# Deeper buffering in the expert stage of a transformer kernel: eight places for rows, row numbers and results, five sets of weights

## The diff under test

Row numbers and results get eight places instead of four, slot rows eight instead of four, weights five sets instead of three. The new places lie in tiles that the earlier stages are done with (`row`, `out_sb`, `ctxT`, `ctx_o`, `v_x[0]`, the third of `q_st`, the second half of each `X`). Set 4 is loaded once the last attention is through, set 3 once the scatters have landed, behind the slot rows of the first three experts. The waits of VectorE on landed adds (`c_add`) reach four pairs back instead of two.

```diff
--- before.py
+++ after.py
@@ -240,17 +240,21 @@
                  router_mem[:, :, :, :].rearrange("p a b s -> p (a b s)")]
         empty_rows = row[0][:, 0, :]
 
-        NW, NX, NY = 3, 4, 4
+        NW, NX, NY, NID = 5, 8, 8, 8
         WGU = 2 * DT * FH
-        ewgu = [exps_flat[:, i * WGU:(i + 1) * WGU].rearrange("p (u a f) -> p u a f", u=2, a=DT) for i in range(NW)]
-        down_mem = [exps_flat[0:FC, NW * WGU + i * 2 * D:NW * WGU + (i + 1) * 2 * D].rearrange("p (a d) -> p a d", a=2)
-                    for i in range(NW)]
+        ewgu = [[exps_flat[:, (2 * i + u) * DT * FH:(2 * i + u + 1) * DT * FH] for u in range(2)] for i in range(3)]
+        ewgu.append([t[:, :, :].rearrange("p t r -> p (t r)")[:, 0:DT * FH] for t in row])
+        ewgu.append([t[:, 0:DT * FH] for t in (out_sb[:, :, :].rearrange("p g s -> p (g s)"), ctxT[:, :, :].rearrange("p a s -> p (a s)"))])
+        ewgu = [[t.rearrange("p (a f) -> p a f", a=DT) for t in pair] for pair in ewgu]
+        down_flat = [exps_flat[:, 6 * DT * FH + i * 2 * D:6 * DT * FH + (i + 1) * 2 * D] for i in range(3)]
+        down_flat += [ctx_o[:, :, :].rearrange("p t d -> p (t d)"), v_x[0][:, :, :, :].rearrange("p t h r -> p (t h r)")]
+        down_mem = [t[0:FC, 0:2 * D].rearrange("p (a d) -> p a d", a=2) for t in down_flat]
         erow = [t[:, :, :].rearrange("p n s -> p (n s)")[:, i * ROW:(i + 1) * ROW].bitcast(F32)
-                for t in q_st[0:2] for i in range(2)]
-        eid = [sidx[0][:, 0, i:i + 1] for i in range(NX)]
+                for t in q_st for i in range(3)][0:NX]
+        eid = [sidx[0][:, 0, i:i + 1] for i in range(NID)]
         exT = [t[:, i, :].rearrange("p (a t) -> p a t", a=DT) for t in xhat for i in range(2)]
         ehid = [sT_a[:, :, i * P:(i + 1) * P] for i in range(2)]
-        ey = [X[i][:, 0, :] for i in range(NY)]
+        ey = [X[i // 2][:, i % 2, :] for i in range(NY)]
         same = [hid[:, i, 0:P] for i in range(2)]
 
         misc = ps("misc")
@@ -435,22 +439,32 @@
                     if e == 0:
                         sp.wait_ge(t_av, 2 * HALVES)
                         sp.wait_ge(v_w, CHUNKS)
-                        for n in range(NW):
+
+                        def load_expert(n):
                             for u, w in enumerate((wg_in, wu_in)):
-                                sp.e.dma_start(ewgu[n][:, u], w[n].rearrange("(a p) f -> p a f", p=P)).then_inc(
-                                    c_gu[n], 16)
+                                sp.e.dma_start(ewgu[n][u], w[n].rearrange("(a p) f -> p a f", p=P)).then_inc(c_gu[n], 16)
                             sp.e.dma_start(down_mem[n], wd_in[n].rearrange("(a p) d -> p a d", p=FC)).then_inc(
                                 c_down[n], 16)
+
+                        for n in range(3):
+                            load_expert(n)
+                        sp.wait_ge(v_co, HALVES)
+                        sp.wait_ge(p_xc, NB)
+                        sp.wait_ge(a_out, HALVES)
+                        sp.wait_ge(t_out, HALVES)
+                        load_expert(4)
                         for s_ in c_scat:
                             sp.wait_ge(s_, 128 * NB)
                         for n in range(NX):
                             sp.e.dma_start(erow[n], slots_dram[n * CAP:(n + 1) * CAP, :]).then_inc(c_er[n], 16)
+                            if n == 2:
+                                load_expert(3)
                 elif what == "e_gate":
                     e = a[0] + NW
                     if e < NE:
                         sp.wait_ge(t_eg, e - NW + 1)
                         for u, w in enumerate((wg_in, wu_in)):
-                            sp.e.dma_start(ewgu[e % NW][:, u], w[e].rearrange("(a p) f -> p a f", p=P)).then_inc(
+                            sp.e.dma_start(ewgu[e % NW][u], w[e].rearrange("(a p) f -> p a f", p=P)).then_inc(
                                 c_gu[e % NW], 16)
                 elif what == "e_down":
                     e = a[0] + NW
@@ -554,7 +568,7 @@
                     for e in (2 * pair, 2 * pair + 1):
                         pool.wait_ge(v_ey, e + 1)
                         pool.e.indirect_dma_start(
-                            out=out_pad, out_offset=bass.IndirectOffsetOnAxis(ap=eid[e % NX], axis=0), in_=ey[e % NY],
+                            out=out_pad, out_offset=bass.IndirectOffsetOnAxis(ap=eid[e % NID], axis=0), in_=ey[e % NY],
                             in_offset=None, bounds_check=T + 2 * P - 1, oob_is_err=True, compute_op=ALU.add).then_inc(
                                 c_add, 16)
             pool.wait_ge(c_add, 16 * NE)
@@ -988,8 +1002,8 @@
                     low_no, high_no = (erow[e % NX][:, ROW - 1:ROW] for e in (low, high))
                     dve.wait_ge(c_er[low % NX], 16 * (low // NX + 1))
                     dve.wait_ge(c_er[high % NX], 16 * (high // NX + 1))
-                    dve.wait_ge(c_add, 32 * max(0, pair - 1))
-                    dve.e.tensor_copy(eid[high % NX], high_no).then_inc(v_id, 1)
+                    dve.wait_ge(c_add, 32 * max(0, pair - NID // 2 + 1))
+                    dve.e.tensor_copy(eid[high % NID], high_no).then_inc(v_id, 1)
                     dve.e.tensor_tensor(id_step, spare_row, low_no, ALU.subtract).then_inc(*seq.up())
                     dve.wait_ge(t_same, pair + 1)
                     dve.wait_ge(t_dup, pair - 1)
@@ -998,7 +1012,7 @@
                     dve.wait_ge(v_same, pair + 1)
                     dve.e.tensor_reduce(id_flag, same[pair % 2], AX_X, ALU.max).then_inc(*seq.up())
                     dve.wait_ge(v_seq, seq.n)
-                    dve.e.scalar_tensor_tensor(eid[low % NX], id_step, id_flag, low_no, ALU.mult, ALU.add).then_inc(v_id, 1)
+                    dve.e.scalar_tensor_tensor(eid[low % NID], id_step, id_flag, low_no, ALU.mult, ALU.add).then_inc(v_id, 1)
                 elif what == "e_gate":
                     e, = a
                     v = mixp[e % 2][0:FC, :].rearrange("p (u f s) -> p u f s", u=2, f=2)
@@ -1303,7 +1317,7 @@
                             j = 2 * u + f
                             for dt in range(DT):
                                 m = pe.e.matmul(mixp[e % 2][0:FC, j * P:(j + 1) * P],
-                                                ewgu[e % NW][:, u, dt, f * FC:(f + 1) * FC], exT[e % 4][:, dt, :],
+                                                ewgu[e % NW][u][:, dt, f * FC:(f + 1) * FC], exT[e % 4][:, dt, :],
                                                 start=(dt == 0), stop=(dt == DT - 1))
                     m.then_inc(t_eg, 1)
                 elif what == "e_down":
```

## The program it belongs to

```python
x = x + _L0_xattn_ref(_layernorm(x), ctx, ctx, Wq, bq, Wk, bk, Wv, bv, Wo, bo)
x = x + _L0_ffn_ref(_layernorm(x), P_w, U1, U2, U3, W1, W2, b2)
x = x + _L1_xattn_ref(_layernorm(x), ctx, ctx)
x = x + _L1_ffn_ref(_layernorm(x), router_w, w_gate, w_up, w_down, ws_gate_up, ws_down)

# _L1_ffn_ref: E, K, F, C = 64, 8, 192, 128; T = 8192 tokens, D = 256
probs = jax.nn.softmax(x @ router_w.T)
topk_w, topk_ids = jax.lax.top_k(probs, K)              # normalised weights
x_buf = zeros((E * C + 1, D)).at[idx].set(x[tok])       # C slots an expert
g = jnp.einsum('ecd,edf->ecf', xb, w_gate)
u = jnp.einsum('ecd,edf->ecf', xb, w_up)
y = jnp.einsum('ecf,efd->ecd', jax.nn.silu(g) * u, w_down)
routed = segment_sum(y[safe] * flat_w * valid, tok)     # added to each token
out = routed + shared                                   # shared: a dense gated layer
```

## Baseline

| | before |
|---|---|
| median of 3 runs (lowest, highest) | 3064.32 us (3053.79, 3065.41) |
| the profiled execution: time, span | 3047.07 us, 3045.3 us |
| mean granted TensorE clock | 0.961 |
| TensorE, VectorE, GpSimd busy in the whole span | 91%, 73%, 27% |
| the same in 2800 to 2900 us, inside the expert stage | 79%, 33%, 34% |
| first and last scatter-add issued by GpSimd | 2770.33 us, 3041.48 us |

### Its profile

One profiled execution on the slowest core, in us unless ns is written; L12 is line 12 of the kernel. 1 busy time (PEld: TensorE's weight loads), 2 busy tenths in 40 slices (PEclk: granted clock), 3 DMA queues, 4 the chain that ended last, 5 costly groups with the idle time before them and its releaser, 6 DMA issues. The chain is left out here.

```text
span 3045.3 us, 62413 instructions
## 1 busy us (share of the span) xinstructions
PE 2756.7 (91%) x23816; PEld 2300.0 (76%) x23816; DVE 2207.9 (73%) x5944; ACT 1040.1 (34%) x1524; POOL 819.3 (27%) x858
## 2 busy tenths in 40 slices
PE   2599999999999999999999999999999999866777
PEld 1488888888888888888888888888888888635666
DVE  2467888888788888888888888888787887632333
ACT  1223333333333333333333333333333333211111
POOL 1000122222222222222222222222222222334333
PEclk9689999999999999999999999999999999958999
DMA  6512333333322222222222222222222221107887
GB/s 185 175 61 87 97 116 108 95 98 95 94 82 83 79 83 86 85 80 80 76 83 85 80 80 85 80 83 85 76 82 74 85 79 37 50 26 175 198 205 169
DMA packets 334502, 293.87 MB, mean 97 GB/s; under 512 B 60765, under 2 KB 329879, under 8 KB 334204
## 3 DMA queue, kind: packets, MB, share of 16 engines
q1 hardware_dynamic: 300412, 270.71, 29.6%
q0 software_dynamic: 33792, 19.17, 3.6%
HBM read 182.18 MB, written 178.81 MB: 119 GB/s over the span
## 5 line engine op out<-in xcount | busy, mean ns | idle before, releaser
L648 ACT ACTIVATE exps<-second 128x1024 f32<-128x1024 f32 x512 | 525.6, 1027 | 785.6 <-PE second L1130 777.4
L543 POOL DMA_INDIRECT expert_slots<-row,sidx x512 | 508.2, 993 | 793.4 <-PE first L1112 556.3
L1210 PE MATMUL mixp<-w_h,r_part_h 128*128 128x256 f32 x3072 | 670.0, 299 | 39.9 <-DVE hid L901 23.8
L817 DVE TENSOR_REDUCE nm<-first 128x4 f32<-128x1024 f32 x512 | 623.0, 1217 | 99.8 <-PE first L1112 99.6
L1210 PE MATMUL mixp<-w_h,r_part_l 128*128 128x256 f32 x3072 | 610.6, 280 | 0.0
L1210 PE MATMUL mixp<-w_l,r_part_h 128*128 128x256 f32 x3072 | 610.3, 280 | 0.0
L1210 PEld LDWEIGHTS mixp<-w_h,r_part_h 128*128 128x128 f32 x3072 | 468.4, 189 | 97.9 <-DVE hid L901 32.9
L1210 PEld LDWEIGHTS mixp<-w_l,r_part_h 128*128 128x128 f32 x3072 | 469.2, 188 | 0.0
L1210 PEld LDWEIGHTS mixp<-w_h,r_part_l 128*128 128x128 f32 x3072 | 468.9, 188 | 0.0
L901 DVE SCALAR_TENSOR_TENSOR x_mem<-mixp,C,x_mem 128x256 f32<-128x256 f32 x768 | 329.6, 476 | 116.4 <-PE mixp L1210 116.0
L901 DVE SCALAR_TENSOR_TENSOR hid<-mixp,C,hid 128x256 f32<-128x256 f32 x704 | 300.6, 474 | 35.8 <-PE mixp L1210 33.8
(11 more groups left out here) (203 smaller groups left out, 3586.4 us busy)
## 6 DMA issues: line engine op xcount, KB each, us to landing
qst<-q_parts SPq DMA_DIRECT2D x768, 64.0 KB
kst<-k_parts SPq DMA_DIRECT2D x768, 64.0 KB
q_parts<-nat_h SPq DMA_DIRECT2D x64, 256.0 KB, 2.6
q_parts<-nat_l SPq DMA_DIRECT2D x64, 256.0 KB, 3.3
exps<-in_wg SPq DMA_DIRECT2D x64, 192.0 KB, 3.0
exps<-in_wu SPq DMA_DIRECT2D x64, 192.0 KB, 3.9
exps<-in_wd SPq DMA_DIRECT2D x64, 192.0 KB, 4.2
expert_slots<-row SPq DMA_DIRECT2D x8, 1284.0 KB, 11.0
```

The source lines that it names most:

```text
L543: pool.e.indirect_dma_start(out=slots_dram, out_offset=bass.IndirectOffsetOnAxis(ap=sidx[b % 2][:, t, k:k + 1], axis=0), in_=row[b % 2][:, ...
L648: act.e.activation(exps[:, j % NU, :, :, :].rearrange("p k t s -> p (k t s)"), second[:, :, :].rearrange("p k s -> p (k s)"), ACT.Exp, sca ...
L817: dve.e.tensor_reduce(nm[u % 2][:, :, 2 * j:2 * j + 2].rearrange("p t k -> p k t"), first[:, :, :].rearrange("p k (t s) -> p k t s", t=TIL ...
L1210: m = pe.e.matmul(mixp[q % 2][:, t * D:(t + 1) * D], src[i][:, dt, t * P:(t + 1) * P], wmix[n][j][:, l, dt, :], start=(k == 0), stop=(k == ...
```

## Timing with the edit

The kernel needs nearly the same time, 0.35% less.

| | before | after |
|---|---|---|
| median (lowest to highest) | 3064.86 us (3049.52 to 3070.12), 14 runs | 3052.64 us (3045.05 to 3060.7), 14 runs |
| ratio after to before, 95% interval | | 0.9965 (0.9952 to 0.9978) |
| the profiled execution: time, span | 3047.07, 3045.3 us | 3060.7, 3058.9 us |
| last scatter of rows issued | 2756.19 us | 2773.86 us |
| first low add, last low add | 2770.33, 3039.63 us | 2787.45, 3053.30 us |

The kernel is faster by 0.35% (0.22 to 0.48%), 10.7 us of 3064.86. The profiled execution of after is a long one and that of before a short one: their last scatters, ahead of all that the change touches, stand 17.7 us apart. So spans are not compared here, only the stage from the first to the last low add.

A forecast was written before the change was run, and what follows sets the result against it. GpSimd's scatter-adds were taken to bound the experts' stage. Over 32 pairs, 0.55 us idle time saved less 0.2 us longer landing gives 11 us, to 3053 us, range 3036 to 3070.

The forecast's parts named there:

- the adds set the pace: In the last stage, the 64 experts, about 280 of 3045 us, GpSimd's scatter-adds set the pace, 8.64 us a period.
- GpSimd's wait for their landing: GpSimd waits for all earlier adds before it begins a pair, 6.77 us from high issue to next low; the change leaves it.
- The idle time between the two adds: Idle between a pair's low and high add goes, as VectorE's results are ready: 0.47 to 0.63 us a pair, 15 to 20 us.
- The growth of the landing: From a high add to the next low one, deeper loads cost 0.2 us a pair, a third to half of the gain.
- both deeper loads would let more transfers queue ahead of the adds: Five sets of weights and eight places of rows queue more loads ahead of the adds, on DMA engines already 0.83 busy.
- The extra loads ahead of the first expert: Before the experts' stage, these added loads are off the path; no cost was counted for them.

## Review

### Why the prediction held, and which term was mis-sized

**The main cause.** Eight places for results and row numbers instead of four let VectorE finish results while GpSimd's scatter-adds are still on their way. That gives the gain. With these places alone the kernel took 3041.62 us where the kernel before took 3055.19 on the same chip, a ratio of 0.9959 (0.9945 to 0.9974); that is at least the whole gain of the change, 0.9965 (0.9952 to 0.9978). The deeper loads alone, eight places of slot rows and five weight sets, made the kernel slower, 1.0027 (1.0013 to 1.0042). The same places give the gain in two ways. In the kernel after, the idle time between the two adds of a pair goes, less what the deeper loads take back. With the places alone that idle time hardly fell (34.5 to 31.8 us in sum); there the time from a high add to the next low one did, 187.0 to 175.9 us, a way that the prediction did not see.

**That the adds set the pace, and that GpSimd's wait for their landing stays.** This held. One pair of adds begins when all earlier ones have landed; of a period of 8.69 us before (269.3 us over 31), 6.03 us lay between a high add's start and the next low one's.

**The idle time between the two adds.** The prediction said that 0.47 to 0.63 us a pair would go, 15 to 20 us in all, since VectorE would no longer hold back the high result. The idle time went from 34.5 to 16.1 us, 18.4 us or 0.57 a pair, and repeated (16.0) in a second trace.

**The growth of the landing.** This is the term of the sum that was mis-sized. The prediction took 0.2 us a pair, a third to a half of the gain, 6.4 us in all. The time from high add to next low add grew from 187.0 to 202.0 us in one trace of the kernel after and 198.0 in the other: 15.0 and 11.0 us, 0.48 and 0.35 us a pair, 60 to 82% of the 18.4 us won. That leaves 3.4 and 7.4 us of stage in the traces, against the 11 us that were summed up.

**Why it grows.** The prediction said that both deeper loads would let more transfers queue ahead of the adds. For the weight sets that did not show: with four places of slot rows, five sets gave landings (the times from a high add to the next low one, in sum) of 172.0 us and three gave 175.9. The places of slot rows do it: with eight of them and three weight sets the landings were 195.3 us. There VectorE runs ahead until it stands for a landed pair of adds, 103.5 us in a stretch of 200 us; each landing then frees two experts at once, and in the kernel after their eight loads go out within about 5 us (median 5.2), mostly while the next adds are in flight. With four places the experts go at the pace of their own row loads, and in the first 4.5 us after a low add 0.52 of a pair's load bytes are issued instead of 0.66 to 0.69. The DMA engines are then 0.82 busy in the first 3 us after a low add and 0.93 in the rest of the period; in the kernel after they are 0.60 and 0.98. So the same bytes leave a gap first and meet the adds in a crowd later. That the places of rows lengthen the landing is shown; that the burst is how they do it fits these numbers, but no run changed the timing of the loads alone. That running among the weight loads lengthens the landing at all was shown by leaving them out after the fifth expert: 4.84 us a pair from high add to next low one instead of 6.51, and 3009.95 us in all. The deeper loads lengthened it by themselves as well: without the new places of results, and with most adds of a pair as far apart as before, it grew from 187.0 to 205.7 us.

The Trainium skill, "DMA: Bandwidth & Descriptors", section "Queues, rings and completion order", says that a DMA engine takes turns, a packet at a time, between the queues that have work for it. By that rule an add shares its engines with the loads whenever the load queue holds anything, however much, and loses nothing to loads that are issued once it has landed. The runs agree with that: five instead of three weight sets left the landings alike (172.0 and 175.9 us), and with eight places of slot rows, when more of the loads are issued beside the adds, they took 195.3 and 202.0.

**What else was off.** The prediction counted the deeper loads as nothing but a cost. They have one small use at the end: the experts are ahead of the adds, the last load is issued in the 27th of 32 pairs (in the 30th before), and the last four landings take 4.75 us each instead of 5.67, 3.7 us in all. It is within the sums above. The weight sets are not needed for it: with three sets and eight places of rows these landings took 4.81 us. The extra loads ahead of the first expert cost nothing, as said: from the last scatter to the first add 13.59 us passed, 13.60 without them, 14.14 before.

**The total.** 3053 us was said, 3052.64 measured. The agreement is closer than the traces bear out: the medians differ by 12.2 us, the ratio gives 10.7 (6.7 to 14.7), and the stage in the traces, with 0.5 us ahead of it, 4 to 8. The two meet only at the edge. That the sum, with a landing term about half of what was measured, still came out at the median is in part luck. One trace of before is all there is of it, and the stage of after varied by 4 us between two traces; whether the stage of before is usually longer than in its trace stays open.

### What to carry to other kernels

When two chains are coupled by a buffer, deepen the buffer between them (here the results that wait for their add) and look at what paces each chain afterwards. A deeper buffer of a load on the same DMA engines can cost, as the eight places of slot rows did here: the loads were then released by the landing of the slow transfer, in a burst, beside the next one. Before adding one, read from the timeline what releases those loads and when; keep the fetch that is spread by its own chain.

### What the runs showed of the hardware

Two adds of the stage, the high ones of the 8th and of the 23rd pair, were held back in every kernel, the one without later weight loads too, always at the same places in the order. In the kernel after:

```profile
2854.20 1.55 POOL L570 DMA_INDIRECT out<-x_mem,sidx  x1 [2.77 <-DMA out<-x_mem,sidx]
...
2985.91 1.56 POOL L570 DMA_INDIRECT out<-x_mem,sidx  x1 [2.82 <-DMA out<-x_mem,sidx]
```

They waited 2.8 us where their neighbours waited 0.30, and 2.85 and 3.89 us where the weight loads were left out; before, 4.29 and 3.03. They are the 16th and the 46th add, 30 issues apart. Nearly all rows say that the wait ends with an add's landing (with eight places of results and row numbers alone, the first of the two names nothing); the cause was not examined. It accounts for about 5 of the 16.1 us of idle time that are left after.
